# A six-block decoder on eight cores: the first parcels of weights divided anew, warm-up products on ones, and the lanes' orders merged again

## The chip, the cores and the metric

The program runs on the 8 cores of one Trainium2 chip. Each core works on its own 4 of the 32 sequences, with the same weights, and no core talks to another. The time is that of the slowest core, in device microseconds.

## The reference

Each sequence has 128 tokens of 128 channels, and a context of the same size with a mask. Six blocks follow one another, each as x = layernorm(x + block(x)):

```
x = ln(x + mamba(x))          # RMS norm, in-projection, causal conv of 4 taps, selective scan, gate, out-projection
x = ln(x + cross1(x, ctx))    # one head, masked softmax over the context
x = ln(x + choice(x))         # 8 experts, each takes its 32 best tokens
x = ln(x + linear_attn(x))    # 16 heads, elu(q)+1, elu(k)+1
x = ln(x + cross2(x, ctx))    # 16 heads of 8
x = ln(x + mixture(x))        # 6 experts, two per token
```

The change is about the first block. Its lines that matter here:

```
xn = x * rsqrt(mean(x*x) + eps) * norm_w
z, x_ssm, B, C, dt_raw = split(xn @ in_proj.T)
u = conv_b + sum_k shift(x_ssm, k) * conv_w[:, k];   xh = silu(u)
dt = softplus(dt_raw + dt_bias);   dA = exp(-exp(A_log) * dt)
h_t = h_{t-1} * dA_t + dt_t * xh_t B_t;   y_t = C_t h_t + D * xh_t
out = x + (y * silu(z)) @ out_proj.T
```

## The kernel before, in words

A core's four sequences are two lanes of two; every step of the network is written once and run for lane 0 and lane 1. Tiles are 128 partitions by 256 (two sequences side by side), matmuls are float32 into eight PSUM banks, four for each lane.

Each engine runs its own list of steps. The order in which the two lanes' steps are merged on an engine is a string in the table TURNS: "0" is lane 0's next step, "1" lane 1's, and in the string of PE a letter is a dummy product (idle, L410) of 512 columns into bank a to h, whose only use is to keep PE at work. Before, its operands are the first columns of the parcel w_shapes read as bfloat16 (dense). A step waits on semaphores for what it reads.

The weights come as eleven parcels, each one DMA of SyncE's queue, listed in PIECES. They are issued in this order, without a wait: x of lane 0, shapes, mamba, conv, x of lane 1, rows, the context of lane 0, cross, and the rest. "shapes" holds the identity, the triangular masks and the small vectors; "mamba" the first block's projections (dtT, inT and the B and C rows bc); "conv" the taps, broadcast over the partitions; "rows" the vectors broadcast over partitions, among them A_log, the decay logarithms.

The first block's beginning, by engine, with lines of the kernel before:

- VectorE: the lane's statistics (m_stats, L894 to L939), then the normed tile R (m_norm, L945), after a power by GpSimd (m_rstd, L1496). Lane 0's m_norm also makes the taps: four products w_taps = in-projection x conv taps (conv_weights, L956), which wait for mamba and conv. Then m_dt_rows (L961, L964), m_dt_one (L981 to L987) and m_dt (L970 to L1007), which first derives a few vectors from shapes and from exp(A_log).
- PE: the product of B and C rows (L403), the transpose of R (m_xt, L422), dt (L433), B-C (m_bc, L427), the taps (m_xs, L460, two halves for each of two column blocks), then m_gram, m_z, m_xhr (L489), and the segment sums m_seg (L497) with the mask strict.
- ScalarE: the copy w_gram (L1306), T with norm_w as scale (m_xt, L1326), copies of the banks (L1314; with bias convb these are u0 and u1), exp and ln of dt (L1338, L1342), tanh of u and of z (L1346, L1359), the decay rows (m_rd1, L1353) from the mask tri, and the exponentials of the segments m_l (L1364). exp and ln and tanh lie in different tables; a table load stands in the list as ACT_TABLE_LOAD.
- GpSimd: the powers, two memsets of KS (set_stack, L1509), twice x (L1525), the decay rows of the lane's first sequence (m_rd0, L1533).

The block ends with m_out on PE (L525) and the residual on VectorE (L924). The gate on PE's start is this:

```
pe.wait_ge(*loaded("mamba"))
mm(bank[1][3][:, 0:P], w_bc[:, 1, :], w_bc[:, 0, :], ...).then_inc(gram_weight, 1)
pe.wait_ge(*loaded("shapes"))
pe.wait_ge(constants, N_CONSTANTS)
```

Of the kernel before, what the change touches and what calls it, by code (L numbers as in the profile page):

```python
# [22 lines left out]
BF16 = mybir.dt.bfloat16  # L23
# [19 lines left out]
FT1 = HID1 // P  # L43
SLOTS = 6
KROWS = SLOTS * HD
PAIR = 64 + KROWS
# [12 lines left out]
PIECES = {  # L59
    "shapes": {"ident": P, "tri": P, "strict": P, "head_mask": P, "head_cols": NH, "slot_id": CAP, "before": NE1 * NE1,  # L60
               "normw": 1, "D2": NC, "convb": NC, "dtb": GB * HS, "xbq0": 1, "xbk0": 1,
               "xbq1": 1, "xbk1": 1, "bg": GB * NE1, "b1": NE1 * FT1},
    "mamba": {"dtT": 32, "inT": 4 * P, "bc": 2 * P},
    "conv": {"taps": TAPS * NC * P},
    "rows": {"A_log": HS, "xbo0": P, "lbo": P, "xbv": P, "xbo1": P},
    "cross": {"outT": NC * P, "wk0": P, "wk1": P, "wq0": P, "wo0": P},
# [68 lines left out]
TURNS = {  # L135
    "sp": "01010101",
    "pe":
        "0000001010110101001000011b0111101001100cc01cccccccc0cc01cccc011cccc1c0c01cc0100010100010000001001001"
        "0111110110101011111111010bb0fffff1hh101001hhh1001010gg0gggg01110fff1110b1bb1bb1bb01c0001000ff0ff1011"
        "1011011ddd10dd101000000100111110111111010100101000101001100001010111111",  # L140
    "dve":
        "0010100101000100011000111100010011010000100110011111111111000000011010011010111001001001000111111111"
        "00001111011010000101001101011101",
    "act":
        "0000100010101001010111110100100011110010100000101101011011101101010000111111000000000111110111101001"
        "111100001101",
    "pool": "0110000111000010111011001101100101",
}
# [15 lines left out]
def decoder(nc, x, ctx_r, ctx_t, mask, w, out):  # L164
    stack = ExitStack()

    def sb(name, shape, dt=F32):
        return stack.enter_context(nc.sbuf_tensor(name, shape, dt))

    with stack:  # L170
# [3 lines left out]
        counted = {name: per_lane(name + "_") for name in COUNTED}  # L174
        constants = semaphore("constants")
        gram_weight, gram_weight_sb = semaphore("gram_weight"), semaphore("gram_weight_sb")
# [40 lines left out]
        def loaded(part):  # L217

            return weights_in[part], 16
# [13 lines left out]
        ones_row = sb("ones_row", [32, P], BF16)  # L233
        ones = sb("ones", [P, 1])
        table = sb("table", [P, 1])
        neg_half = sb("neg_half", [P, GB])
# [91 lines left out]
        def _(sp):  # L328
# [50 lines left out]
            load_x(0)  # L379
            load_weights("shapes")  # L380
            load_weights("mamba")
            load_weights("conv")
            load_x(1)
            load_weights("rows")
            load_ctx(0)
# [13 lines left out]
        def _(pe):  # L399
            pe.wait_ge(*loaded("mamba"))  # L400
            mm, tr = pe.matmul, pe.transpose

            mm(bank[1][3][:, 0:P], w_bc[:, 1, :], w_bc[:, 0, :], start=True, stop=True).then_inc(gram_weight, 1)  # L403
            pe.wait_ge(*loaded("shapes"))
            pe.wait_ge(constants, N_CONSTANTS)

            last_read[1, 3] = gram_weight_sb, 1
            dense = wt["shapes"][:, 0:BW // 2].bitcast(BF16)

# [82 lines left out]
            def m_seg(b):  # L492

                def step(g):
                    pe.wait_ge(*at(g, f"m_rd{b}"))
                    pe.wait_ge(*at(g, "m_gram_sb"))
                    mm(bank[g][2 * b][:], strict, flat(decays(g, b)), start=True, stop=True)\  # L497
                        .then_inc(sig(f"m_seg{b}", g), 1)
                return step
# [379 lines left out]
        @block.vector  # L879
        def _(dve):  # L880
            dve.memset(ones[:], 1.0).then_inc(constants, 1)
            dve.memset(neg_half[:], -0.5).then_inc(constants, 1)
# [419 lines left out]
        def _(act):  # L1302
# [3 lines left out]
            act.activation(w_gram[:], bank[1][3][:, 0:P], ACT.Copy).then_inc(gram_weight_sb, 1)  # L1306
            act.wait_ge(*loaded("shapes"))

# [24 lines left out]
            def m_dt_exp(g):  # L1333
                if g == 0:
                    act.wait_ge(*loaded("rows"))
                    act.activation(neg_a_exp[:], piece["A_log"], ACT.Exp).then_inc(scaled, 1)
                act.wait_ge(*at(g, "m_dt_neg"))
                act.activation(sm[2][g][:, 0:GB * HS], sm[1][g][:, 0:GB * HS], ACT.Exp).then_inc(sig("m_dt_exp", g), 1)  # L1338
# [10 lines left out]
            def m_rd1(g):  # L1349

                act.wait_ge(*at(g, "m_decay"))
                for h in range(HS):
                    last = act.activation(decays(g, 1)[:, h, :], tri, ACT.Copy, scale=sm[5][g][:, HS + h:HS + h + 1])  # L1353
                last.then_inc(sig("m_rd1", g), 1)
# [135 lines left out]
        def _(pool):  # L1490
# [28 lines left out]
            def m_twice(g):  # L1519

                if g == 0:
                    pool.wait_ge(*loaded("shapes"))
                pool.wait_ge(*at(g, "m_xt_sb"))
# [4 lines left out]
            def m_rd0(g):  # L1528

                pool.wait_ge(*at(g, "m_decay"))  # L1530
                apart(pool)
# [117 lines left out]
```

## Time and profile before

| | |
|---|---|
| median of 3 runs | 156.15 us (155.97 to 156.21) |
| the profiled execution | 155.88 us |
| spans of its eight cores | 151.7 to 153.4 us, core 6 the slowest |
| granted TensorE clock, mean of a core | 0.994 to 0.998 |

The page of one of its cores, of 152.7 us:

```profile
PE 134.3 (88%) x1239; PEld 101.9 (67%) x1239; DVE 85.3 (56%) x306; ACT 74.4 (49%) x161; POOL 30.6 (20%) x50
...
PE   0079999997988999999999999999999999999960
...
DVE  3148475875867552634015766798922638244683
ACT  3015899755123158522893252435669743772200
POOL 0107527740650210022100310130000110000011
PEclk9999999999999999999999999999999999999997
DMA  5899999994182000000000000000000000000002
```

The first line has busy us, share of the span and instructions of each engine. The others cut the span into 40 slices; a digit is the busy share of a slice in tenths, for PEclk the granted clock, for DMA the mean share of the 16 DMA engines. Span is the time from a core's first instruction to its last; the execution's own time is about 2.5 us longer.

### The profile page before, as it was taken

The page shows a single profiled execution, that of the slowest core. Times are in us where ns is not written, and L with a number is a line of the kernel's source. Part 1 is how long each engine was busy: PE and PEld are TensorE (multiplying, and loading weights), DVE is VectorE, ACT ScalarE, POOL GpSimd, SP SyncE. Part 2 cuts the span into 40 slices and gives each one's busy share as a digit, 9 for nine tenths or more (in the row PEclk, how much of TensorE's full clock was granted, in tenths as well). Part 3 has the DMA queues.
Part 4 walks back from the last instruction along what each step waited for, and adds up shares of the span by engine and source line. Part 5 has one row for each costly group of instructions (what it writes and reads, how often), then busy time and mean ns, then how long its engine had stood idle before and what let it go on. Part 6 is the DMA issues. An engine that isn't in the chain of part 4 may idle for free.

```text
span 152.7 us, 3187 instructions; the slowest of 8 cores (151.7 to 153.4 us)
## 1 busy us (share of the span) xinstructions
PE 134.3 (88%) x1239; PEld 101.9 (67%) x1239; DVE 85.3 (56%) x306; ACT 74.4 (49%) x161; POOL 30.6 (20%) x50
## 2 busy tenths in 40 slices
PE   0079999997988999999999999999999999999960
PEld 0068875735634699889998478565446579889960
DVE  3148475875867552634015766798922638244683
ACT  3015899755123158522893252435669743772200
POOL 0107527740650210022100310130000110000011
PEclk9999999999999999999999999999999999999997
DMA  5899999994182000000000000000000000000002
GB/s 103 226 217 312 322 327 322 362 307 143 52 200 58 4 0 0 4 2 4 0 0 4 0 2 4 0 0 2 6 4 4 0 0 0 4 0 2 0 0 69
DMA packets 5046, 11.71 MB, mean 77 GB/s; under 512 B 546, under 2 KB 3560, under 8 KB 4648
## 3 DMA queue, kind: packets, MB, share of 16 engines
q1 hardware_dynamic: 5032, 11.52, 25.3%
q8 instruction: 9, 0.15, 0.4%
q14 instruction: 5, 0.04, 0.1%
HBM read 10.44 MB, written 1.05 MB: 75 GB/s over the span
## 4 chain that ended last, share of the span: by engine, by line
PE 62%; DVE 15%; ACT 11%; issue 4%; DMA 4%; SPq 1%; POOLq 0%; POOL 0%; DVEq 0%; ACTq 0%
PE bank L619 7%; PE bank L830 7%; PE bank L849 6%; PE bank L415 5%; PE bank L422 4%; DMA w_mamba<-in_w_mamba 4%; PE bank L638 4%; DVE sm L889 4%; PE bank L427 3%; PE bank L717 3%; PE bank L440 3%; PE bank L460 3%; PE bank L782 2%; DVE small L1113 2%; PE bank L433 2%
## 5 line engine op out<-in xcount | busy, mean ns | idle before, releaser
L1503 POOL TENSOR_TENSOR sm<-mv,neg_half 128x2 f32<-128x2 f32 x12 | 8.4, 696 | 75.6 <-DVE mv L897 75.6
L415 PE MATMUL bank<-w_shapes 128*128 128x512 bf16 x63 | 17.8, 381 | 0.0
L619 PEld LDWEIGHTS bank<-A,w_choice 128*128 128x128 f32 x128 | 15.1, 192 | 0.4 <-DVE A L1132 0.3
L619 PE MATMUL bank<-A,w_choice 128*128 128x64 f32 x128 | 15.2, 272 | 0.1
L1467 ACT ACTIVATE HF<-bank,w_shapes 128x256 f32<-128x256 f32 x24 | 9.9, 474 | 8.3 <-PE bank L830 5.3
L1314 ACT ACTIVATE A<-bank 128x256 f32<-128x256 f32 (+1 forms) x14 | 5.3, 382 | 15.4 <-PE bank L638 4.9
L889 DVE TENSOR_REDUCE sm<-bank 128x4 f32<-128x512 f32 (+2 forms) x20 | 11.1, 601 | 2.6 <-PE bank L433 2.1
L830 PE MATMUL bank<-T,w_mixture 128*128 128x256 f32 x48 | 12.0, 385 | 0.1
L849 PEld LDWEIGHTS bank<-w_mixture,HF 128*128 128x128 f32 x96 | 11.5, 192 | 0.2
L849 PE MATMUL bank<-w_mixture,HF 128*128 128x128 f32 x96 | 11.6, 276 | 0.0
L913 DVE TENSOR_SCALAR X<-R,mv,sm 128x128 f32<-128x128 f32 x24 | 7.5, 354 | 5.8 <-POOL sm L1503 5.7
L830 PEld LDWEIGHTS bank<-T,w_mixture 128*128 128x128 f32 x48 | 8.5, 190 | 1.4 <-ACT HF L1467 0.5
L460 PE MATMUL bank<-T,w_taps 128*128 128x256 f32 (+3 forms) x32 | 9.2, 427 | 0.0
L1314 ACT ACTIVATE T<-bank 128x256 f32<-128x256 f32 x10 | 3.8, 381 | 10.8 <-PE bank L422 10.8
L1282 DVE SCALAR_TENSOR_TENSOR R<-bank,sm,R 128x128 f32<-128x128 f32 x24 | 7.0, 343 | 3.7 <-PE bank L849 3.4
L460 PEld LDWEIGHTS bank<-T,w_taps 128*128 128x128 f32 x32 | 7.0, 225 | 1.6 <-issue 0.5
L415 PEld LDWEIGHTS bank<-w_shapes 128*128 128x128 bf16 x63 | 5.7, 101 | 3.6 <-issue 0.6
L638 PE MATMUL bank<-w_choice_down,HID 128*32 128x128 f32 x256 | 7.8, 274 | 0.0
L403 PE MATMUL bank<-w_mamba 128*128 128x128 f32 x2 | 0.8, 501 | 7.9 <-DMA w_mamba<-in_w_mamba 7.9
L638 PEld LDWEIGHTS bank<-w_choice_down,HID 128*32 128x32 f32 x256 | 6.7, 110 | 0.2
L1399 ACT ACTIVATE HID<-bank 128x512 f32<-128x512 f32 x8 | 4.7, 597 | 4.2 <-PE bank L619 4.2
L894 DVE BATCH_NORM_STATS2 st<-R 128x6 f32<-128x128 f32 x24 | 5.8, 285 | 0.5
(219 smaller groups left out, 264.8 us busy)
## 6 DMA issues: line engine op xcount, KB each, us to landing
w_choice<-in_w_choice SPq DMA_DIRECT2D x1, 2064.0 KB, 15.2
w_choice_down<-in_w_choice_down SPq DMA_DIRECT2D x1, 2048.0 KB, 20.4
w_mixture<-in_w_mixture SPq DMA_DIRECT2D x1, 1552.0 KB, 26.0
KS<-k_parts SPq DMA_DIRECT2D x4, 192.0 KB, 3.9
w_select<-in_w_select SPq DMA_DIRECT2D x1, 672.0 KB, 21.8
w_conv<-in_w_conv SPq DMA_DIRECT2D x1, 512.0 KB, 7.6
k_parts<-KPART SPq DMA_DIRECT2D x4, 128.0 KB, 3.4
w_mamba<-in_w_mamba SPq DMA_DIRECT2D x1, 400.0 KB, 6.2
```

The costliest lines, as they stand in the source:

```text
L415: mm(bank[g][k][:], dense[:, 0:P], dense, start=True, stop=True)
L460: last = mm(xs[:, :, ago:], w_taps[:, TAPS - 1 - ago, c * P:(c + 1) * P], T[g][:, :, :P - ago], start=(ago == 0), stop=(ago == TAPS - 1), ...
L619: last = mm(bank[g][1 - p % 2][:, spot:spot + SLOT], w1[:, e, f * P:(f + 1) * P], tokens, start=True, stop=True, skip_group_check=True)
L638: last = mm(bank[g][3 - half][32 * q:32 * q + 32, b * P:(b + 1) * P], HID[g][:, 2 * half + q // 2, spot:spot + CAP], w2[:, 4 * half + q, f ...
L830: last = mm(bank[g][e % 2][:, f * W:(f + 1) * W], we1[:, e, f * P:(f + 1) * P], flat(T[g]), start=True, stop=True)
L849: last = mm(bank[g][3 - e % 2][:, b * P:(b + 1) * P], HFW[g][:, e % 4, f * W + b * P:f * W + (b + 1) * P], we2[:, e, f, :], start=(f == 0) ...
L889: return dve.tensor_reduce(out_, in_, AX.X, op, negate=negate)
L913: dve.tensor_scalar(X[g][:, b, :], R[g][:, b, :], mv[g][:, b, 0:1], sm[6][g][:, b:b + 1], ALU.subtract, ALU.mult).then_inc(sig(f"n{n}_row{ ...
L1282: last = dve.scalar_tensor_tensor(R[g][:, b, :], bank[g][3 - e % 2][:, b * P:(b + 1) * P], sm[6][g][:, b * NE1 + e:b * NE1 + e + 1], R[g][ ...
L1314: act.activation(dst(g), bank[g][k][0:rows, 0:cols], ACT.Identity if bias is not None else ACT.Copy, scale=scale, **kw).then_inc(sig(step, ...
L1467: act.activation(HFW[g][:, e % 4, f * W:(f + 1) * W], bank[g][e % 2][:, f * W:(f + 1) * W], ACT.Gelu, bias=piece["b1"][:, FT1 * e + f:FT1 ...
L1503: pool.tensor_tensor(sm[6][g][:, 0:GB], mv[g][:, :, 1], neg_half[:], ALU.pow)\
```

## The change

Parcels. A new parcel "first" (431 columns) is issued right after x of lane 0: from shapes the identity, norm_w, dt_bias and the conv bias, from mamba dtT and bc, from rows A_log, now spread over the partitions on the host. "mamba" keeps inT alone (512 columns instead of 800). "shapes" (498 instead of 637) moves behind x of lane 1. The waits follow: ScalarE and PE begin on "first"; the steps that read tri or strict (m_rd0, m_rd1, m_seg) wait for "shapes" themselves. exp(A_log) moves from lane 0's m_dt_exp to ScalarE's beginning, ahead of T.

Dummies. VectorE's first instruction sets a tile warm to ones (128 x 256 float32, read as bfloat16). PE begins with 13 products on it, which wait for that alone, and all later dummies read it too.

Orders. The TURNS of all engines are new, at the beginning above all, with swaps also in the first experts and in the last mixture; PE's string has 66 dummies instead of 63.

```
 PIECES = {
+    "first": {"ident": P, "normw": 1, "dtb": GB * HS, "A_log": HS, "convb": NC, "dtT": 32, "bc": 2 * P},
-    "shapes": {"ident": P, "tri": P, "strict": P, ..., "normw": 1, "D2": NC, "convb": NC, "dtb": GB * HS, ...},
+    "shapes": {"tri": P, "strict": P, ..., "D2": NC, ...},
-    "mamba": {"dtT": 32, "inT": 4 * P, "bc": 2 * P},
+    "mamba": {"inT": 4 * P},
-    "rows": {"A_log": HS, "xbo0": P, "lbo": P, "xbv": P, "xbo1": P},
+    "rows": {"xbo0": P, "lbo": P, "xbv": P, "xbo1": P},
...
-    "sp": "01010101",
+    "sp": "11000101",
-        "0000001010110101001000011b0111101001100cc01cccccccc0cc01cccc011cccc1c0c01cc0100010100010000001001001"
+        "0000000010f11010101000011h011a10101011010cc01cccccccc0cc01cccc011cccc1c0c01cc010001001000100000001g1"
...
             load_x(0)
-            load_weights("shapes")
+            load_weights("first")
             load_weights("mamba")
             load_weights("conv")
             load_x(1)
+            load_weights("shapes")
             load_weights("rows")
...
-            pe.wait_ge(*loaded("mamba"))
+            dense = warm[:].bitcast(BF16)
+            pe.wait_ge(warm_set, 1)
+            for _ in range(WARMUP):
+                mm(bank[1][0][:], dense[:, 0:P], dense, start=True, stop=True)
+            pe.wait_ge(*loaded("first"))
             mm(bank[1][3][:, 0:P], w_bc[:, 1, :], w_bc[:, 0, :], start=True, stop=True).then_inc(gram_weight, 1)
-            pe.wait_ge(*loaded("shapes"))
             pe.wait_ge(constants, N_CONSTANTS)
...
             def m_seg(b):
                 def step(g):
+                    pe.wait_ge(*loaded("shapes"))
...
+            dve.memset(warm[:], TWO_ONES).then_inc(warm_set, 1)
...
-            act.wait_ge(*loaded("shapes"))
+            act.wait_ge(*loaded("first"))
+            act.activation(neg_a_exp[:], piece["A_log"], ACT.Exp).then_inc(scaled, 1)
...
             def m_dt_exp(g):
-                if g == 0:
-                    act.wait_ge(*loaded("rows"))
-                    act.activation(neg_a_exp[:], piece["A_log"], ACT.Exp).then_inc(scaled, 1)
...
             def m_rd1(g):
+                act.wait_ge(*loaded("shapes"))
...
             def m_twice(g):
-                if g == 0:
-                    pool.wait_ge(*loaded("shapes"))
...
             def m_rd0(g):
+                pool.wait_ge(*loaded("shapes"))
```

PE's list from its start, before (bank01 is bank 1 of lane 0; R and T are the normed and the transposed tile):

```order
L403 MATMUL bank13<-w_mamba 128x128
L422 MATMUL bank00<-w_shapes,R0 128x128 x2
L433 MATMUL bank03<-w_mamba,T0 128x4 x2
L427 MATMUL bank00<-T0,w_gram 128x256
L460 MATMUL bank01<-T0,w_taps 128x256
L460 MATMUL bank01<-T0,w_taps 128x2x127
L460 MATMUL bank01<-T0,w_taps 128x2x126
L460 MATMUL bank01<-T0,w_taps 128x2x125
L460 MATMUL bank02<-T0,w_taps 128x256
L460 MATMUL bank02<-T0,w_taps 128x2x127
L422 MATMUL bank10<-w_shapes,R1 128x128 x2
L460 MATMUL bank02<-T0,w_taps 128x2x126
```

and now:

```order
L410 MATMUL bank10<-warm 128x512 x13
L412 MATMUL bank13<-w_first 128x128
L429 MATMUL bank00<-w_first,R0 128x128 x2
L440 MATMUL bank03<-w_first,T0 128x4 x2
L434 MATMUL bank00<-T0,w_gram 128x256
L467 MATMUL bank01<-T0,w_taps 128x256
L467 MATMUL bank01<-T0,w_taps 128x2x127
L467 MATMUL bank01<-T0,w_taps 128x2x126
L467 MATMUL bank01<-T0,w_taps 128x2x125
L467 MATMUL bank02<-T0,w_taps 128x256
L467 MATMUL bank02<-T0,w_taps 128x2x127
L467 MATMUL bank02<-T0,w_taps 128x2x126
```

Thirteen dummies stand ahead, B-C reads w_first, and lane 1's transpose (bank10<-…,R1) no longer stands between the taps of lane 0.

VectorE's list from lane 0's normed rows R0, before:

```order
L945 TENSOR_SCALAR R0<-A47_0,sm6_0 128x128 x2
L956 TENSOR_TENSOR w_taps<-w_mamba,w_conv 128x256 x4
L894 BN_STATS st9_1<-A47_1 128x6 x2
L897 BN_AGGR mv1<-st9_1 128x2 x2
L936 TENSOR_TENSOR sm0_1<-mv1 128x2
L939 SCALAR_TENSOR_TENSOR sm7_1<-mv1,sm0_1 128x2
L961 TENSOR_TENSOR sm0_0<-bank03,w_shapes 128x8
L964 SCALAR_TENSOR_TENSOR sm1_0<-sm0_0 128x8
L945 TENSOR_SCALAR R1<-A47_1,sm6_1 128x128 x2
L981 TENSOR_SCALAR sm3_0<-sm2_0 128x8
```

and now:

```order
L954 TENSOR_SCALAR R0<-A47_0,sm6_0 128x128 x2
L965 TENSOR_TENSOR w_taps<-w_mamba,w_conv 128x256 x4
L970 TENSOR_TENSOR sm0_0<-bank03,w_first 128x8
L973 SCALAR_TENSOR_TENSOR sm1_0<-sm0_0 128x8
L903 BN_STATS st9_1<-A47_1 128x6 x2
L906 BN_AGGR mv1<-st9_1 128x2 x2
L945 TENSOR_TENSOR sm0_1<-mv1 128x2
L948 SCALAR_TENSOR_TENSOR sm7_1<-mv1,sm0_1 128x2
L990 TENSOR_SCALAR sm3_0<-sm2_0 128x8
L993 TENSOR_SCALAR sm4_0<-sm3_0 128x8
L996 RECIPROCAL sm5_0<-sm4_0 128x8
```

Lane 0's dt (L970, L973; before L961, L964) has moved ahead of lane 1's statistics, and m_dt_one (L990 to L996) ahead of lane 1's normed rows R1.

ScalarE's list from T of lane 0, before:

```order
L1326 ACTIVATE T0<-bank00,w_shapes 128x256
L1314 ACTIVATE A03_0<-bank00 128x256
L1336 ACTIVATE neg_a_exp<-w_rows 128x4
L1338 ACTIVATE sm2_0<-sm1_0 128x8
L1342 ACT_TABLE_LOAD
L1342 ACTIVATE sm1_0<-sm3_0 128x8
L1326 ACTIVATE T1<-bank10,w_shapes 128x256
L1314 ACTIVATE A47_0<-bank01,w_shapes 128x256
L1314 ACTIVATE A47_0<-bank02,w_shapes 128x256
L1346 ACT_TABLE_LOAD
L1346 ACTIVATE HF_0<-A47_0 128x512
L1314 ACTIVATE A03_1<-bank10 128x256
```

and now:

```order
L1317 ACTIVATE neg_a_exp<-w_first 128x4
L1336 ACTIVATE T0<-bank00,w_first 128x256
L1324 ACTIVATE A03_0<-bank00 128x256
L1345 ACTIVATE sm2_0<-sm1_0 128x8
L1349 ACT_TABLE_LOAD
L1349 ACTIVATE sm1_0<-sm3_0 128x8
L1324 ACTIVATE A47_0<-bank01,w_first 128x256
L1324 ACTIVATE A47_0<-bank02,w_first 128x256
L1353 ACT_TABLE_LOAD
L1353 ACTIVATE HF_0<-A47_0 128x512
L1336 ACTIVATE T1<-bank10,w_first 128x256
```

exp(A_log) stands ahead of T0, and T of lane 1 behind lane 0's u (A47_0) and its tanh (HF_0).

## Rows read from the trace of the kernel before

**Rows 1.** Cores: span in us and mean granted TensorE clock.

```profile
core 0: 151.7 us, clock 0.994
...
core 6: 153.4 us, clock 0.995
```

**Rows 2.** Chain that ended last, core 6: start us, length us, what.

```profile
1.19 0.41 SPq L345
1.64 6.66 DMA w_mamba<-in_w_mamba
...
9.66 0.48 ACT T L1326
10.19 1.02 PE bank L433 x4
...
12.26 4.12 PE bank L460 x12
...
24.75 0.61 ACT HF L1364
...
29.40 1.16 PE bank L525 x8
...
86.33 1.08 PE bank L415 x5
```

**Rows 3.** The same view of core 0.

```profile
1.63 5.37 DMA w_mamba<-in_w_mamba
...
27.75 1.16 PE bank L525 x8
```

**Rows 4.** The same view of core 1.

```profile
3.05 11.77 DMA w_rows<-in_w_rows
```

**Rows 5.** Taps on PE, 12 to 13 and 18.7 to 19.5 us: ns min/median/max, starts.

```profile
L460 PE MATMUL bank<-T,w_taps x3: 632/634/634, 12.1 to 12.9; 128*128 128x256 f32 x2, 128*128 128x254 f32 x1
...
L460 PE MATMUL bank<-T,w_taps x4: 377/378/379, 18.7 to 19.3; 128*128 128x256 f32 x2, 128*128 128x254 f32 x2
```

**Rows 6.** Timeline of VectorE: start us, us, instruction [idle before <-releaser].

```profile
2.86 0.49 DVE L894 BATCH_NORM_STATS2 st<-A 128x6 f32<-128x128 f32 x2 [1.77 <-DMA A<-in_x]
...
4.84 0.48 DVE L945 TENSOR_SCALAR R<-A,sm 128x128 f32<-128x128 f32 x2 [0.88 <-POOL sm L1496]
9.70 1.43 DVE L956 TENSOR_TENSOR w_taps<-w_mamba,w_conv 128x256 f32<-128x256 f32 x4 [4.38 <-DMA w_conv<-in_w_conv]
...
12.95 1.89 DVE L945 TENSOR_SCALAR R<-A,sm 128x128 f32<-128x128 f32 x2 [0.52 <-POOL sm L1496]
```

**Rows 7.** DMA issues, core 6: parcel, KB, us from issue to landing.

```profile
w_conv<-in_w_conv SPq DMA_DIRECT2D x1, 512.0 KB, 7.5
...
w_shapes<-in_w_shapes SPq DMA_DIRECT2D x1, 318.5 KB, 4.4
w_rows<-in_w_rows SPq DMA_DIRECT2D x1, 258.0 KB, 8.4
```

**Rows 8.** The same view of core 1.

```profile
w_conv<-in_w_conv SPq DMA_DIRECT2D x1, 512.0 KB, 8.7
...
w_mamba<-in_w_mamba SPq DMA_DIRECT2D x1, 400.0 KB, 6.2
```

**Rows 9.** Timeline of GpSimd.

```profile
12.86 1.84 POOL L1509 MEMSET KS<- 128x1024 f32 x2
```

**Rows 10.** Timeline of ScalarE.

```profile
17.98 1.28 ACT L1346 ACT_TABLE_LOAD   x1
19.27 0.63 ACT L1346 ACTIVATE HF<-A 128x512 f32<-128x512 f32 x1
...
20.07 1.26 ACT L1353 ACTIVATE PT<-w_shapes,sm 128x128 f32<-128x128 f32 x4
```

**Rows 11.** Stretches of the end: length, busy per engine, PEclk, DMA share, GB/s.

```profile
148.00:150.00 2.00, 0.25 (x3) 0.06 (x1) 1.83 (x9) 0.00 (x0) 0.70 (x2) 1.00 0.00 0
...
151.00:152.00 1.00, 0.00 (x0) 0.00 (x0) 0.06 (x1) 0.00 (x0) 0.00 (x0) 0.91 0.47 137
```

More of the change, by code:

```diff
@@ L44 @@
 SLOTS = 6
+WARMUP = 13
 KROWS = SLOTS * HD
@@ L59 @@
 PIECES = {
-    "shapes": {"ident": P, "tri": P, "strict": P, "head_mask": P, "head_cols": NH, "slot_id": CAP, "before": NE1 * NE1,
-               "normw": 1, "D2": NC, "convb": NC, "dtb": GB * HS, "xbq0": 1, "xbk0": 1,
+    "first": {"ident": P, "normw": 1, "dtb": GB * HS, "A_log": HS, "convb": NC, "dtT": 32,
+              "bc": 2 * P},
+    "shapes": {"tri": P, "strict": P, "head_mask": P, "head_cols": NH, "slot_id": CAP, "before": NE1 * NE1,
+               "D2": NC,  "xbq0": 1, "xbk0": 1,
                "xbq1": 1, "xbk1": 1, "bg": GB * NE1, "b1": NE1 * FT1},
-    "mamba": {"dtT": 32, "inT": 4 * P, "bc": 2 * P},
+    "mamba": {"inT": 4 * P},
     "conv": {"taps": TAPS * NC * P},
-    "rows": {"A_log": HS, "xbo0": P, "lbo": P, "xbv": P, "xbo1": P},
+    "rows": {"xbo0": P, "lbo": P, "xbv": P, "xbo1": P},
     "cross": {"outT": NC * P, "wk0": P, "wk1": P, "wq0": P, "wo0": P},
@@ L135 @@
 TURNS = {
-    "sp": "01010101",
+    "sp": "11000101",
     "pe":
-        "0000001010110101001000011b0111101001100cc01cccccccc0cc01cccc011cccc1c0c01cc0100010100010000001001001"
-        "0111110110101011111111010bb0fffff1hh101001hhh1001010gg0gggg01110fff1110b1bb1bb1bb01c0001000ff0ff1011"
-        "1011011ddd10dd101000000100111110111111010100101000101001100001010111111",
+        "0000000010f11010101000011h011a10101011010cc01cccccccc0cc01cccc011cccc1c0c01cc010001001000100000001g1"
+        "0010111110110110011111111010bb0fffff1hh101001hhh1001010gg0gggg01110fff1110b1bb1bb1bb01c0001000ff0ff1"
+        "0111011011ddd10dd101000000100111110111101110110001100100100010001010111111",
     "dve":
-        "0010100101000100011000111100010011010000100110011111111111000000011010011010111001001001000111111111"
-        "00001111011010000101001101011101",
+        "0001010001001001010011011010010011010000100110011111111111000000011010010110111001001001000111111111"
+        "00001111010101010001010101011101",
     "act":
-        "0000100010101001010111110100100011110010100000101101011011101101010000111111000000000111110111101001"
-        "111100001101",
-    "pool": "0110000111000010111011001101100101",
+        "0000000100111000011111010101100011110010010000101110011011101101010000111111000000000111110111101010"
+        "111001100011",
+    "pool": "0101001010000110111011001101100101",
 }
@@ L174, in decoder @@
         counted = {name: per_lane(name + "_") for name in COUNTED}
-        constants = semaphore("constants")
+        constants, warm_set = semaphore("constants"), semaphore("warm_set")
         gram_weight, gram_weight_sb = semaphore("gram_weight"), semaphore("gram_weight_sb")
@@ L234, in decoder @@
         ones = sb("ones", [P, 1])
+        warm = sb("warm", [P, BW // 2])
         table = sb("table", [P, 1])
@@ L399, in _ @@
         def _(pe):
-            pe.wait_ge(*loaded("mamba"))
             mm, tr = pe.matmul, pe.transpose
+            dense = warm[:].bitcast(BF16)
[3 more added lines that the diff above has]
+            pe.wait_ge(*loaded("first"))
             mm(bank[1][3][:, 0:P], w_bc[:, 1, :], w_bc[:, 0, :], start=True, stop=True).then_inc(gram_weight, 1)
-            pe.wait_ge(*loaded("shapes"))
             pe.wait_ge(constants, N_CONSTANTS)
             last_read[1, 3] = gram_weight_sb, 1
-            dense = wt["shapes"][:, 0:BW // 2].bitcast(BF16)
             def idle(spot):
@@ L1607 @@
         "dtT": padded(f["L0_attn_in_proj_w"].T[:, 6 * P:]),
-        "A_log": f["L0_attn_A_log"], "xbo0": f["L0_xattn_bo"], "lbo": f["L1_attn_b_out"],
+        "A_log": np.tile(f["L0_attn_A_log"], (P, 1)), "xbo0": f["L0_xattn_bo"], "lbo": f["L1_attn_b_out"],
         "xbv": f["L1_xattn_bv"], "xbo1": f["L1_xattn_bo"],
```

## The prediction

> **What bounds the kernel now.** I read the cores first [rows 1]. Core 6 is the slowest, 153.4 us of span; the execution took 155.88, so 2.5 us lie around the span. The median of the three runs is 156.15, 0.27 above this execution; a measurement of this kernel can tell about 0.2% (0.3 us) from no change. The sum below is made against 155.88 and then moved by 0.27.
>
> Next the chain that ended last, for its beginning [rows 2]. On core 6 nothing of the model's arithmetic but lane 0's norm runs until w_mamba has landed: its load lasts from 1.64 to 8.30. Then lane 0's transposed tile T (ACT, 9.66), the taps (PE, 12.26 to 16.38), ScalarE's row of functions with the exponentials of the segments at 24.75, and lane 0's output projection at 29.40. The reader should see that 8.3 us pass before PE's first product, and that PE and then ScalarE are the line from there.
>
> How much of a gain in the first microseconds reaches the end? Core 0 answers that: its w_mamba lands 1.3 us earlier (1.63 + 5.37 = 7.00), its output projection starts at 27.75, 1.65 before core 6's [rows 3], and its span is 1.7 us shorter [rows 1]. So what is won here is kept to the end, as long as no new wait takes it. And what bounds differs by core: core 1 waited for another parcel, w_rows, with the decay logarithms, until 3.05 + 11.77 = 14.82 [rows 4]. The time is that of the slowest core, so a change must serve all of these.
>
> The clock: the granted-clock column reads 1.00 from the start, so the early level has to be read off the steps. The taps' instructions start about 0.43 us apart at 12 us and take 634 ns; like ones at 18.7 us start 0.2 apart and take 378 [rows 5]. That is the lower level, 1.2 GHz, against 2.4. The 12 tap instructions in 4.12 us [rows 2] are some 7 of 0.43 and 5 of 0.216, so the clock rose near 15.1: 6.8 us after PE's first product at 8.34 and 4.9 after its unbroken work began at 10.19.
>
> **The parcels.** A column of a parcel is 128 x 4 bytes, half a KB. Before: x 128, shapes 318.5, mamba 400, conv 512 KB. They landed at 2.86 (what ended VectorE's first wait [rows 6]), 1.19 + 4.4 = 5.6 [rows 2, 7], 8.3, and about 9.6 (VectorE's products of the taps start at 9.70, ended by this load [rows 6]). Now: x 128, first 215.5, mamba 256, conv 512. First is complete after 343.5 KB; on the line from 128 KB at 2.86 to 446.5 KB at 5.6 that is 4.7 us. Conv is complete after 1111.5 KB instead of 1358.5. On the line from 846.5 KB at 8.3 to 1358.5 at 9.6 this is 8.97; in proportion over all bytes after x it is 8.25. The line is the nearer row, since it is the end of the stream; 8.25 stays as the low end. Core 1's mamba came at 1.6 + 6.2 = 7.8 and its conv 8.7 us after its issue at 2.1, at 10.8 [rows 8]; the same line puts it near 9.35 there, the high end. The slowest core decides, so I take 9.1, and work the steps out at 8.97. The parcel shapes (tri, strict) now lands after x of lane 1, near 10.1, and is first needed at 14.4, below; rows no longer gates anyone early. Both cost nothing; if shapes were four microseconds late, VectorE's first read of D2 and all behind it would wait.
>
> **The warm-up.** VectorE sets a 128x256 tile; GpSimd's memsets of four times that take 0.92 each [rows 9], so 0.1 to 0.9, and I take 0.4: the dummies start at 1.3. A dummy steps by 0.216 at the upper level (1.08 for 5 [rows 2]) and, as the taps, by 0.43 at the lower; 13 end by 6.9 at the latest. With the rise 4.9 us after the start, at 6.2, they end at 6.6; with 6.8, at 8.1, they end at 6.9 and the next products are slow. Lane 0's normed tile is there at 5.3 [rows 6], first at 4.7, so the dummies, not the data, gate the B-C product: a loss of at most 1.6 us on that branch, but the branch has slack, as follows. From w_mamba to T were 1.36 us, four steps of it slow; now 0.9, plus 0.1 for the exponential of A_log ahead of T on ScalarE: T at 7.5, 2.1 earlier than now. From T's start to the first tap, 12.1 [rows 5], were 2.4 with eight slow steps in them; now 1.4, and PE stands before the taps at 8.9.
>
> **From the taps on.** The first weight of the taps comes 0.1 + 0.45 after conv, at 9.5 [rows 6]: conv is now what PE waits for, 0.6 us. Sixteen instructions at 0.216 end at 13.0, without lane 1's turn among them. VectorE: four products to 10.4, dt's bias and minimum to 10.8, lane 1's statistics 1.1 to 11.8, GpSimd's power, 0.88 with its hand-overs [rows 6], to 12.6. Lane 1's two rows then run beside the two memsets of KS as they did before, 1.89 instead of 0.48 us [rows 6, 9], to 14.4; the decays are ready at 15.5, a microsecond earlier than now. ScalarE: exp of dt at 11.05, table load of 1.28, ln at 12.6, the two u at 12.7 and 13.2, load, tanh at 15.0 against 19.27 [rows 10]; T of lane 1 at 15.5, the decay rows 1.26, tanh of z at 17.05, B-C of lane 1, exp of lane 1's dt at 17.85, load, ln at 19.4, load, and the segments at 20.9 against 24.75: 3.85 us earlier. The projection of lane 0 follows at 25.5 against 29.40. Lane 1's products fill PE behind it, and its own projection moves by as much.
>
> Here a rule of the Trainium skill speaks against the change. The trace: PE's last product ends at 148.25, and the clock falls only within 151 to 152 [rows 11], after some three microseconds without any. Between the dummies and the taps PE now idles twice, 0.5 and 0.6 us, far less. The page "TensorE: Matmul & The Clock Gate", section "A second HAM failure mode: psum-queue depth-cycling", has a kernel whose PE rests briefly again and again between groups of products and swings between the two clocks. By the rows the sum stands; by that rule the taps run slow once more, which is a rival below.
>
> **Further on.** From lane 0's next projection the order is that of before but for a few swaps. In the experts ScalarE now copies lane 0's turned weights ahead of lane 1's exponentials: between nothing and the 0.63 of a function over a whole bank [rows 10]. PE's order has two quarters of the down products moved ahead of that wait to cover it; I take 0.2. In the last mixture lane 0's gelu is put ahead of lane 1's tanh; PE would meet its result at about the same time: zero, at most 0.3 either way. SyncE now sends lane 1's key parts first; lane 0's stack waits for them, but is read much later. Three more dummies in the order stand where PE waits anyway: zero; if the waits they fill go, 0.216 each.
>
> **Sum.** -3.9 at the projection, +0.15 for conv at 9.1 instead of 8.97, +0.2 in the experts: -3.55, so 152.33 for the profiled execution and **152.6** against the median. Its own range: conv at 8.25 to 9.4 gives 151.6 to 152.9; with 0.3 either way for the new order, 151.3 to 153.2.
>
> **Rivals.**
> - The clock has not risen when the taps come, on at least one of eight cores. For: rises came up to 6.8 us after PE's start, and the dummies last 5.6. Price: taps begin near 10.4, rise at about 8.6 + 4.9 = 13.5, they end near 15.5 instead of 13.0: 2.4 us. Time 155.0, chance 0.09.
> - The clock falls back between the dummies and the taps (the rule above). Falling near 9.5 and rising 4.9 later, the taps end near 15.4: the same 155.0. Against: the fall in [rows 11] came after a much longer rest. Chance 0.06.
> - The parcels come no earlier, since what delays them is not their bytes: conv at 10.7 on the slowest core, as now on core 1. Everything from VectorE's products on shifts one for one, +1.6: 154.2, chance 0.11. For: w_rows landed 3.4 us later on core 1 than on core 6 (11.77 against 8.4 from issue [rows 4, 7]) at equal bytes.
> - The other side, slower: the same place, but one core's conv lands after 12.6. Behind the four tap products on VectorE now stand lane 0's dt, lane 1's statistics and norm, so each microsecond beyond 12.6 is lost whole. At 13.3: 156.8. For: such a delay did befall core 1's w_rows; against: conv came at 9.6 and 10.8 on the two cores shown, and 247 KB fewer are ahead of it. Chance 0.05.
> - The change does not do what it says: the early gain is eaten by waits between the lanes before the experts. Time 156.1, chance 0.03.
>
> **Numbers.** My forecast has 0.66. The range, 151.2 to 155.0, takes in its own range, the late parcels and half of the two clock rivals. Faster by over 0.2%: 0.66 + 0.11 + 0.14 = 0.91; within 0.2%: 0.04; slower: 0.05.
>
> **What would show it.** Right: PE busy with dummies from about 1.3 to 6.6; tap instructions stepping 0.22 from the first; PE's wait before the taps put down to VectorE's products, and VectorE's to w_conv near 9; the tanh of lane 0 near 15.0, the segments' exponentials near 20.9, the projection near 25.5, and the same distance to the end as before. Wrong: tap steps of 0.43; conv landing after 10; a projection gained whose gain shrinks by 60 us (a wait on lane 1's exponentials) or by 140 us.

## The result and the profile after

The change made the kernel faster: the ratio of its time to that of the kernel before is **0.9852, 95% interval 0.9828 to 0.9875**, which on the median of 156.15 us is 153.8. A second measurement, of the same kernel beside the experiments, gave 0.9852 (0.9805 to 0.9900). The first ratio rests on two executions of the changed kernel (153.73 and 153.90), the second on three. The profiled execution took 153.73 us and is the one read below. Left out of all comparisons here are executions in which some cores had a mean clock near 0.82 over their whole span, and seven others (one of e3_oldorder, two of e4_convlate, four of e5_alogrows at 156.6 to 157.8) that took over 1.5% more than the fastest of their kernel or had one die over 1% behind the other at a lower clock.

The cores of that execution; before, the slowest span was 153.4 and the clocks lay between 0.994 and 0.998 [rows 1]:

```profile
core 0: 149.9 us, clock 0.992
core 1: 151.9 us, clock 0.983
core 2: 151.5 us, clock 0.987
core 3: 149.4 us, clock 0.994
core 4: 148.8 us, clock 0.997
core 5: 149.8 us, clock 0.996
core 6: 149.2 us, clock 0.995
core 7: 149.0 us, clock 0.991
```

Six cores end at 148.8 to 149.9; cores 1 and 2 stand at least 1.6 us behind them, with the two lowest clocks. Two lines of the page of core 1, the slowest, in 40 slices of 3.8 us:

```profile
PE   6969699999987999999999999999999999999960
...
PEclk9987999999999999999999999999999999999997
```

PE is busy from the first slice on, with the dummies on ones, and PEclk has a dip in slices 3 and 4, between 7.6 and 15.2 us. Stretches of core 1 and then of core 6 show where (length, then busy us of PE, PEld, DVE, ACT, POOL with instructions, then PEclk, DMA share, GB/s):

```profile
10.00:11.00 1.00, 0.88 (x2) 0.79 (x3) 1.00 (x5) 0.00 (x0) 0.00 (x0) 0.56 0.87 229
11.00:12.00 1.00, 1.00 (x4) 0.74 (x4) 0.93 (x8) 0.60 (x2) 0.00 (x0) 0.50 1.13 223
12.00:13.00 1.00, 1.00 (x4) 0.84 (x3) 0.78 (x5) 0.99 (x2) 0.57 (x1) 0.50 1.09 319
13.00:14.00 1.00, 1.00 (x5) 0.87 (x4) 0.84 (x2) 0.31 (x2) 1.00 (x3) 0.73 1.03 328
```

```profile
10.00:11.00 1.00, 1.00 (x7) 0.88 (x6) 0.94 (x7) 0.59 (x2) 0.00 (x0) 1.00 0.79 140
11.00:12.00 1.00, 1.00 (x6) 0.89 (x5) 0.79 (x5) 0.99 (x2) 0.55 (x1) 1.00 0.84 181
```

On core 1 the granted clock is at 0.50, the lower level of 1.2 GHz, during the taps: x4 counted in a microsecond where core 6 has x6 or x7, and a median of 629 ns for a tap instruction up to 12.9 us where core 6 has 376. The shares lost in its four stretches are 0.44 + 0.50 + 0.50 + 0.27 = 1.71 us of work at the upper level. What PE had done until then, on core 1 (in brackets the idle time before a group and what ended it) and on core 0, whose clock stayed:

```profile
1.19 5.69 PE L410 MATMUL bank<-warm 128*128 128x512 bf16 x13 [1.19 <-DVE warm L889]
...
7.93 0.61 PE L440 MATMUL bank<-w_first,T 128*128 128x4 f32 x4 [0.61 <-ACT T L1336]
...
10.12 5.35 PE L467 MATMUL bank<-T,w_taps 128*128 128x256 f32 x16 [1.05 <-DVE w_taps L965]
```

```profile
7.08 0.61 PE L440 MATMUL bank<-w_first,T 128*128 128x4 f32 x4 [0.56 <-ACT T L1336]
...
9.79 3.68 PE L467 MATMUL bank<-T,w_taps 128*128 128x256 f32 x16 [1.56 <-DVE w_taps L965]
```

Dummies until 6.9, a rest of 0.61 us ahead of the dt projection, a rest of 1.05 ahead of the taps. Before, the taps met the lower level too, with the rise still to come [rows 5]; now the clock is up at 9 (the four dt products take 0.61 on all eight cores, 1.02 before [rows 2]) and falls back. The chains of core 1 and core 6, in the pieces that answer to [rows 2, 3]:

```profile
2.10 7.43 DMA w_conv<-in_w_conv
10.12 5.37 PE bank L467 x16
...
27.94 1.17 PE bank L533 x8
```

```profile
2.11 6.44 DMA w_conv<-in_w_conv
...
8.65 0.44 DVE w_taps L965
...
9.13 3.69 PE bank L467 x16
...
12.85 0.47 ACT A L1324
...
13.34 1.28 ACT L1353
...
14.64 0.63 ACT HF L1353
```

The load that heads the chain is w_conv in place of w_mamba or w_rows [rows 2, 4]. The taps take 3.69 on core 6 and 5.37 on core 1. ScalarE on core 6, the exponentials of the segments, beside the 24.75 of [rows 2]; the tanh in the chain above, 14.64, stands beside the 19.27 of [rows 10]:

```profile
20.48 1.09 ACT L1372 ACTIVATE HF<-bank 128x512 f32<-128x512 f32 x2
```

Lane 0's projection starts at 25.28 on core 6 (29.40 before) and at 27.94 on core 1. From there to the span's end it is 149.2 - 25.28 = 123.9 and 151.9 - 27.94 = 124.0; before, on core 6, 153.4 - 29.40 = 124.0.

### The profile page after: what moved, and what is told of

The parts are those of the page before. It is cut to its first block, busy times and chain, and to the rows that moved or that the text cites. A ratio compares the mean times of both kernels' runs of the same rounds, so it can differ in the third digit from the quotient of the medians.

```text
span 151.9 us, 3222 instructions; the slowest of 8 cores (148.8 to 151.9 us)
## 1 busy us (share of the span) xinstructions
PE 139.1 (92%) x1255; PEld 103.4 (68%) x1255; DVE 85.1 (56%) x307; ACT 74.1 (49%) x161; POOL 29.6 (19%) x50
## 3 DMA queue, kind: packets, MB, share of 16 engines
HBM read 10.44 MB, written 1.05 MB: 76 GB/s over the span
## 4 chain that ended last, share of the span: by engine, by line
PE 66%; DVE 15%; issue 5%; DMA 5%; ACT 4%; SPq 1%; POOLq 0%; DVEq 0%; POOL 0%
PE bank L627 9%; PE bank L838 7%; PE bank L857 6%; PE bank L467 5%; PE bank L422 5%; DMA w_conv<-in_w_conv 5%; PE bank L429 4%; DVE sm L898 3%; PE bank L646 3%; PE bank L725 3%; PE bank L447 3%; PE bank L434 3%; PE bank L505 2%; PE bank L790 2%; DVE small L1122 2%
## 5 line engine op out<-in xcount | busy, mean ns | idle before, releaser
L422 PE MATMUL bank<-warm 128*128 128x512 bf16 x66 | 18.9, 381 | 0.0
L627 PE MATMUL bank<-A,w_choice 128*128 128x64 f32 x128 | 15.2, 273 | 0.1
L857 PE MATMUL bank<-w_mixture,HF 128*128 128x128 f32 x96 | 11.3, 276 | 0.0
L422 PEld LDWEIGHTS bank<-warm 128*128 128x128 bf16 x66 | 5.9, 101 | 3.7 <-issue 0.6
L410 PE MATMUL bank<-warm 128*128 128x512 bf16 x13 | 5.7, 629 | 1.2 <-DVE warm L889 1.2
## 6 DMA issues: line engine op xcount, KB each, us to landing
w_choice<-in_w_choice SPq DMA_DIRECT2D x1, 2064.0 KB, 13.7
w_choice_down<-in_w_choice_down SPq DMA_DIRECT2D x1, 2048.0 KB, 19.4
```

Source lines behind the costliest of these rows:

```text
L422: mm(bank[g][k][:], dense[:, 0:P], dense, start=True, stop=True)
L627: last = mm(bank[g][1 - p % 2][:, spot:spot + SLOT], w1[:, e, f * P:(f + 1) * P], tokens, start=True, stop=True, skip_group_check=True)
L857: last = mm(bank[g][3 - e % 2][:, b * P:(b + 1) * P], HFW[g][:, e % 4, f * W + b * P:f * W + (b + 1) * P], we2[:, e, f, :], start=(f == 0) ...
```

## The experiments

Theory: the tap weights' landing sets the beginning one for one, and on some cores PE's rests after the warm-up let the clock fall back, 1.7 us on the slowest. Rivals: the fall has nothing to do with the rests; or single parts of the change carry the gain alone.

**The rests filled.** A dummy put where PE would rest is called a filler here. e1_fill puts two dummies of lane 0 ahead of the dt projection and four ahead of the taps into PE's order; e6_filltaps only the four, e7_filldt only the two.

```diff
-        "0000000010f11010101000011h011a1...
+        "0ff00ffff0000010f11010101000011h011a1...   (e1_fill)
+        "000ffff0000010f11010101000011h011a1...     (e6_filltaps)
+        "0ff000000010f11010101000011h011a1...       (e7_filldt)
```

> TensorE gets six more dummy products of lane 0: two in its rest ahead of the dt projection, four in its rest ahead of the 16 tap products. Theory (the fall of the granted clock on cores 1 and 2 followed from TensorE's rests of 0.61 and 1.05 to 1.99 us after the warm-up): no core falls back to 1.2 GHz in the taps, the 16 products take 3.7 us on every core where they took 5.35 on cores 1 and 2, and the slowest core ends at about 150.2 where core 1 ended at 151.9; the time is about 152.2, 1.5 us under the changed kernel's 153.8. Price of the filler: cores whose tap weights land early (4 and 7) wait up to 0.4 to 0.9 us for the dummies to end, which lies under the slowest core. Rival 1 (the rests are not the cause, the fall comes on some cores whatever TensorE does there): cores still fall, 5.3 us for their taps, time 153.8. Rival 2 (the dummies delay the branch of the B-C product and the dt projection by more than the rest they fill): the softplus branch ends later and lane 0's projection on undisturbed cores moves from 16.6 us behind the first tap products of VectorE to 17.5 or more, time 153 or above.

> Of the six filler dummies only the four ahead of the taps; the rest of 0.6 us ahead of the dt projection stays. Theory (it is the long rest ahead of the taps, 1.05 to 1.99 us where the clock fell and 1.5 to 3.9 on all eight cores with late tap weights, that lets the clock go): no core falls back, or one at most; 152.0 to 152.4, ratio 0.975 to 0.978. Rival (the rests count together, the first as much as the second): one to three cores fall back, 5.3 us for their taps, 153.5.

> Of the six filler dummies only the two ahead of the dt projection; the rest of 0.4 to 2 us ahead of the taps stays. Theory (the long rest ahead of the taps lets the clock go): some cores still fall back and their taps take 5.3 us, time 153.4 to 153.9 as the changed kernel. Rival (the first rest is needed for the fall): no core falls, 152.2.

Measured: e1_fill 151.91 to 152.25 us, ratio 0.9754 (0.9713 to 0.9795); e6_filltaps 152.04 to 152.47, ratio 0.9732 (0.9670 to 0.9794). No core fell in either profile. PE of e1_fill on core 7, one of its two slowest (150.4):

```profile
5.94 0.59 PE L422 MATMUL bank<-warm 128*128 128x512 bf16 x2
6.71 0.61 PE L440 MATMUL bank<-w_first,T 128*128 128x4 f32 x4 [0.17 <-ACT T L1336]
...
7.69 1.03 PE L422 MATMUL bank<-warm 128*128 128x512 bf16 x4
10.30 3.68 PE L467 MATMUL bank<-T,w_taps 128*128 128x256 f32 x16 [1.59 <-DVE w_taps L965]
```

The dummies lie in the first rest and at the start of the second; the weights were late there, 1.59 us of rest remain, and the taps still run at 0.22 us each. So the fall hangs on the rests: taking them away, in part, takes it away, and 1.0 to 1.2% of the time with it. e7_filldt, at 0.9781 (0.9685 to 0.9877), ran at 154.2 with two cores fallen (rests of 1.86 and 2.11 ahead of the taps) and at 152.11 and 152.61 with none: its expectation was half met. The second rest alone can let the clock go; with the first filled it did so in one of these three executions, where the changed kernel shows it in all five (the two above, the three of e11_after5 below). That the filled first rest makes it rarer is likely from this, but not shown.

The row of the fall in e7_filldt, on core 6:

```profile
10.14 5.36 PE L467 MATMUL bank<-T,w_taps 128*128 128x256 f32 x16 [2.11 <-DVE w_taps L965]
```

The fillers have a price where the weights land early. In e6_filltaps four cores come to the taps only when the fillers have ended, without a rest; on core 4, its slowest, it is 16.98 from VectorE's first tap product (8.92) to lane 0's projection (25.90), against 16.63 where PE waits for the weights, and on core 2 17.45.

**A longer warm-up in place of fillers.** e10_warm17 has `WARMUP = 17` for 13.

> The changed kernel with 17 dummies on ones in the warm-up in place of 13, no other filler. Four dummies are 0.86 us at 2.4 GHz. Theory (the branch of the B-C product and the dt projection, which the warm-up holds back, has slack of the length of TensorE's rest ahead of the taps, 1.0 to 2.0 us on the cores with late tap weights): the taps of those cores start no later, the rest ahead of them is 0.1 to 1.1 us, fewer cores or none fall to 1.2 GHz, undisturbed slowest span 150.2; time 152.0 to 152.5 with no fall, up to 153.8 where one core still falls. Rival (the branch has no slack): every core's projection moves by 0.86, its distance from VectorE's first tap product from 16.6 to 17.5, and the time is 153 with no fall, 154.7 with one.

Measured: 152.27 in one execution, so there is no interval. No core fell in it. From VectorE's first tap product to the projection core 0 takes 8.84 to 25.47, 16.63, as without the four dummies: there the branch behind the warm-up had the slack. On core 2, whose dummies ended at 7.85, it had not: PE came to the taps at 9.88 without a rest, and from 8.53 to 25.93 it took 17.40, near the rival's 17.5. Core 5 took 16.75. These two are the slowest of this execution, by 0.1: the longer warm-up has used up the slack there.

**The fall again.** e11_after5 is the changed kernel itself.

> The changed kernel once more, unaltered, beside the others on the same chip: how steady the fall is. Theory (the fall depends on TensorE's rest ahead of the taps, 0.4 to 2.0 us by when a core's tap weights land, so it comes on one to three of eight cores in nearly every execution): 153.5 to 154.2, ratio 0.983 to 0.988, with one to three cores at a span of 151.5 to 152.5 and the others at 149 to 150. Rival (the falls of the first profile were a single event): most executions at 152.0 to 152.5, ratio 0.975.

Measured: 153.20, 153.77 and 154.31, ratio 0.9852 (0.9805 to 0.9900). Every one of these has one or two cores at 151.4 to 152.0 us with a clock of 0.982 to 0.987 and the others at 147.9 to 150.2. By these spans and clocks, which are those of the profiled execution's fallen cores, the fall is the rule in this kernel, on changing cores.

**Late tap weights.** e4_convlate:

```diff
-            load_weights("conv")
             load_x(1)
             load_weights("shapes")
+            load_weights("conv")
```

> The parcel of the tap weights is queued behind the second lane's x and the shapes, all else as in the changed kernel. Theory (the landing of the tap weights sets the start of the taps, and with it the end, one for one): the weights land at 10.4 to 10.8 where they landed at 8.2 to 9.5, taps, projection and span of every core stand 1.3 to 1.9 later, and the time is 155.1 to 155.7; TensorE rests longer ahead of the taps, so the clock may fall on more cores than two, which adds 1.7 us to a core that had kept it: up to 157.3. Rival (the B-C product and the dt projection, or the scan of lane 1, set the end and the tap weights have slack): projection and time within 0.3 of the changed kernel, 153.5 to 154.1.

Measured: 155.17 to 157.01, ratio 1.0005 (0.9961 to 1.0049): the whole gain is gone. VectorE's products started at 10.2 to 12.0 where they had started at 8.3 to 9.6, PE rested 1.5 to 3.9 us ahead of the taps, and the clock fell on all eight cores, on core 4 for the whole of the taps (columns as above):

```profile
12.00:14.00 2.00, 2.00 (x6) 1.56 (x6) 1.90 (x11) 1.02 (x2) 0.00 (x0) 0.50 0.97 126
14.00:16.00 2.00, 2.00 (x6) 1.67 (x5) 1.65 (x5) 1.15 (x3) 1.99 (x3) 0.50 1.01 337
16.00:18.00 2.00, 2.00 (x6) 1.57 (x5) 1.78 (x10) 0.00 (x0) 0.89 (x3) 0.53 1.14 375
```

Two costs add up: the landing itself, and 1.5 to 3.1 us of clock (from first tap product to projection 18.1 to 19.7 instead of 16.63). Without a fall, and where PE is free before the weights are there, the landing alone goes through one for one. That distance is 16.63 or 16.64 on core 6 of the changed kernel (8.65 to 25.28), on core 0 (9.31 to 25.95), on the earliest core of e7_filldt (7.13 to 23.76) and on a late one of e12_memset (10.31 to 26.95), over 3.2 us of landing.

**The parts alone.** e2_nowarm has `WARMUP = 0`; e3_oldorder has the table of turns of the kernel before for all engines; e8_parcels has both, so that parcels and decay logarithms stand alone.

> The 13 dummies on ones ahead of the first parcel are left out, all else as in the changed kernel. Theory (the warm-up is what has the clock at 2.4 GHz when the taps begin): the clock rises only after TensorE's first real work, so the 16 taps run wholly or mostly at 1.2 GHz, 0.33 to 0.43 us each, 5.3 to 6.9 us in place of 3.7 on all eight cores; lane 0's projection stands at 27.6 to 28.5 where undisturbed cores have 25.0 to 26.0, and the slowest core ends at 151.9 to 153.2: time 153.8 to 155.1. Rival (the parcels alone make the gain, the dummies on ones are worth nothing): taps of 3.7 us, projection at 25 to 26, time 152.2, below the changed kernel's since no core has a clock to lose.

> Parcels, decay logarithms and warm-up of the changed kernel, but the order of every engine as it was in the kernel before. Theory (the new order is worth about 2 us of the beginning, since in the old one the other lane's steps stand among lane 0's taps on TensorE and ahead of lane 0's activations on ScalarE): lane 0's projection on cores whose clock holds stands at 27 to 28 in place of 25.0 to 26.0, and the time is 154 to 155. Rival (the parcels alone carry the gain, the orders only follow it): projection at 25 to 26 and 153.8 as the changed kernel, or 152.2 if on top of it no core's clock falls, since lane 1's steps then fill TensorE's rests.

> The parcels and the decay logarithms alone: no warm-up, and the order of every engine as in the kernel before. Theory (the parcels are worth the earlier landing by themselves, less what a later rise of the clock takes back): tap products of VectorE at 8.3 to 9.6 and TensorE's taps within 0.5 us of them, the clock rising about 4 us after the taps start, lane 0's projection near 27.6 on the slowest core against 29.4 before: time 154.3, ratio 0.988. Rival (no part stands without the others: warm-up and order were worth 3 us each beside the other parts, and alone the parcels give nothing): time 156.0 to 157, ratio 1.00.

| parts of the change | ratio to before (95%) |
|---|---|
| parcels and logarithms (e8_parcels) | 0.9938 (0.9905 to 0.9970) |
| the same and the warm-up (e3_oldorder) | 0.9927 (0.9895 to 0.9959) |
| the same and the new order (e2_nowarm) | 0.9933 (0.9898 to 0.9969) |
| all (the change) | 0.9852 (0.9828 to 0.9875) |
| all, rests filled (e6_filltaps) | 0.9732 (0.9670 to 0.9794) |

Beside the parcels, the warm-up alone and the order alone add nothing that can be told; together they add 0.8%, and 2% with the rests filled. One reason can be read on PE, core 1 of e3_oldorder and then core 1 of e8_parcels:

```profile
9.58 2.83 PE L467 MATMUL bank<-T,w_taps 128*128 128x256 f32 x12 [0.50 <-DVE w_taps L965]
14.23 0.44 PE L429 MATMUL bank<-w_first,R 128*128 128x128 f32 x2 [1.82 <-DVE R L954]
```

```profile
9.56 4.12 PE L467 MATMUL bank<-T,w_taps 128*128 128x256 f32 x12 [0.30 <-DVE w_taps L965]
14.20 0.44 PE L429 MATMUL bank<-w_first,R 128*128 128x128 f32 x2 [0.52 <-DVE R L954]
```

In the old order lane 1's transpose (L429) stands ahead of the last four taps and waits for lane 1's rows on VectorE. Fast taps end at 12.4 and PE rests 1.82 us; slow ones end at 13.7 and it rests 0.52: lane 1's transpose begins at 14.2 in both, and from first tap product to projection both cores take 18.4. Where the twelve taps are slow from end to end the wait is gone, and a warm-up had up to a microsecond to give: 5.44 us for them and 19.4 to the projection on core 7 of e8_parcels. But in e3_oldorder the clock fell on five of the eight cores, three of them in the taps, two behind the rest of 1.8, and its slowest, core 6, has 5.44 and 19.3 again. What the old order with a warm-up and no fall would give was not run.

The new order takes that wait away, but without the warm-up its taps are slow: 5.97 us for the sixteen on core 2 of e2_nowarm, 18.0 to 19.0 to the projection over the cores. Only where both are done does it fall to 16.63. My rival for e2_nowarm (the warm-up is worth nothing) fell: it ran at 153.8 to 155.7. For e3_oldorder 154 to 155 was expected and 154.4 to 155.5 came, with the projection at 25.9 to 27.5 on the three cores that kept their clock, where 27 to 28 was expected; e8_parcels, 154.0 to 155.6, came out between its theory (154.3) and its rival, nearer the theory.

**The decay logarithms.** e5_alogrows, on e1_fill, puts A_log back into the parcel of rows:

```diff
             def m_dt_exp(g):
+                if g == 0:
+                    act.wait_ge(*loaded("rows"))
+                    act.activation(neg_a_exp[:], piece["A_log"], ACT.Exp).then_inc(scaled, 1)
```

> On the kernel with the six filler dummies (152.0, a ratio of 0.975 to the kernel before) the decay logarithms go back into the parcel of rows, and their exponential back ahead of lane 0's exponential of dt on ScalarE, with the wait for that parcel. Theory (taking this wait away was a part of the gain on every core): the rows land at 12.2 to 14.0, lane 0's exponential of dt starts there in place of 9.7 to 11.6, and ScalarE has 4.2 us from it to lane 0's tanh (a table load, ln, two rows, a second load), so tanh moves from 14.6 to 15.9 to 16.5 to 18.2, and projection and span with it: time 153.3 to 155.4, middle 154.2. Rival (the branch of dt has the slack, what sets the tanh is the end of the tap products): tanh, projection and time as with the filler alone, 152.0 within 0.4.

Measured: 154.06 to 155.56, ratio 0.9923 (0.9873 to 0.9974), against 0.9754 without it. ScalarE on core 6:

```profile
12.75 0.21 ACT L1345 ACTIVATE neg_a_exp<-w_rows 128x4 f32<-128x4 f32 x1 [4.15 <-DMA w_rows<-in_w_rows]
...
16.86 0.63 ACT L1355 ACTIVATE HF<-A 128x512 f32<-128x512 f32 x1
```

The rows land at 12.7 and lane 0's tanh comes 4.1 later, as worked out; tanh stood at 15.5 to 16.9 over the cores (expected 16.5 to 18.2, for rows at 12.2 to 14.0; they came at 11.3 to 13.1), where e1_fill had 14.6 to 15.9. From first tap product to projection core 6 takes 9.28 to 27.50, 1.6 us more than without the wait; core 0, whose rows landed at 11.3 already, loses nothing (9.47 to 26.09). The slowest core, 5, lost more: PE rested 1.02 and 1.85 us for lane 1 there, and the clock fell at 19 us. With this one wait back, all other parts and the fillers together give 0.8% where they gave 2.5.

**Beyond.** e12_memset moves the memsets of the stacks behind lane 0's decay rows on GpSimd, on e6_filltaps. e9_tanh adds two moves: the dt sums ahead of the tap products on VectorE, and a tanh of one column behind lane 0's logarithm on ScalarE.

```diff
-                m_rstd, set_stack, m_twice, m_rd0, set_values, x_kparts,
+                m_rstd, m_twice, m_rd0, set_stack, set_values, x_kparts,
```

```diff
             def m_dt_ln(g):
...
+                if g == 0:
+                    act.activation(table[:], ones[:], ACT.Tanh)
```

> On the kernel with four filler dummies, GpSimd sets the stacks of keys behind lane 0's decay rows, and nothing else: lane 1's two rows on VectorE then have no memset beside them. Theory (the memsets lengthen those rows, 1.89 us instead of 0.48, but ScalarE takes up lane 1's tile only behind lane 0's tanh, and the decays only behind that, so neither is waited for): the rows take 0.48 to 0.6, lane 0's tanh and projection stay (15.2 and 25.8 on slow cores), time 152.2 within 0.3. Rival (the rows are on the line through the decays): projection 0.5 to 1.4 earlier, time 150.8 to 151.7.

> On the kernel with four filler dummies (152.16, slowest span 149.8), three moves by which lane 0's tanh would not wait for its table any more: VectorE takes lane 0's dt sums ahead of the four products of the tap weights; ScalarE runs a tanh of one column on a spare tile behind lane 0's logarithm, so that the table (1.28 us) is loaded while TensorE is at the taps; GpSimd sets the stacks of keys behind lane 0's decay rows. Theory (from the end of the taps the line is copy 0.47, table load 1.28, tanh 0.63, so the load goes from the line, and the decays keep up as lane 1's two rows take 0.5 in place of 1.89 with no memset beside them): lane 0's tanh at 13.8 to 14.0 in place of 15.1 to 15.2 on the slow cores, projection at 24.6 in place of 25.8, time 150.9. Rival (something else is late then, lane 1's transpose or the decays): projection 25.3 or later, time 151.6 to 152.2.

Measured: e12_memset 152.15 to 153.32, ratio 0.9779 (0.9738 to 0.9820). Lane 1's two rows on VectorE took this, in place of the 1.89 of [rows 6]:

```profile
12.72 0.61 DVE L954 TENSOR_SCALAR R<-A,sm 128x128 f32<-128x128 f32 x2 [0.28 <-POOL sm L1504]
```

The distance to the projection stayed at 16.63: the lengthening was real and nobody waited for it. The slowest execution, 153.32, had its first tap products at 10.31 on two cores. By the Trainium skill (page "SBUF — State Buffer", section "SBUF: two separate sides"), VectorE and GpSimd contend for one shared pair of ports. The trace agrees that VectorE is held up: 1.89 us beside two memsets, 0.61 without; that it is the ports is not shown by it.

e9_tanh ran at 151.62 to 151.98, ratio 0.9726 (0.9683 to 0.9768). That is the lowest measured, but its interval lies over that of e6_filltaps. The distance fell to 15.7 (core 2, 9.83 to 25.52), 0.94 less, where 1.2 was expected; the time is that of the rival (151.6 to 152.2), not the 150.9 of the theory. The chain of core 2, its slowest:

```profile
12.38 0.21 ACT sm L1349
...
12.61 1.28 ACT L1351
...
13.91 0.20 ACT table L1351
14.11 0.74 ACT A L1324 x2
...
14.87 0.03 ACT HF L1355
```

Lane 0's logarithm waits at 12.38 for a sum that stands behind lane 1's statistics on VectorE, so the table is there only at 13.9, when the taps end (10.31 + 3.68). The load is off the line, but both copies of the taps' rows now stand behind it, 0.74 us where one of 0.47 stood, and the tanh of one column.

## Why the prediction came out as it did

It gave 152.6 with 151.2 to 155.0; the time was 153.8. The sign and the range held. The forecast's own range, 151.3 to 153.2, missed (its lower end should read 151.45: 8.25 is 0.85 before 9.1, not 1.0). That the wide range held is owed to the room left for late parcels and for the two clock rivals. The step that failed is "By the rows the sum stands", the clock between the dummies and the taps. I read [rows 11], a fall three microseconds after the last product, as if it said that shorter rests are safe. It showed one rest that was long enough, and no bound from below. Tap steps of 0.43 were named as a sign of being wrong; cores 1 and 2 had them.

- **The rule and the rival.** The rule of the Trainium skill that was weighed against the sum (page "TensorE: Matmul & The Clock Gate", section "A second HAM failure mode: psum-queue depth-cycling") says that short rests between groups of products can swing the clock. The trace agrees on core 1, with rests of 0.61 and 1.05 us and then 0.50 granted, and not on core 0, with 0.56 and 1.56 and no fall. The rival built on it had a chance of 0.06 and a price of 2.4 us. It came about on two of eight cores, and those set the time; the price was 5.37 - 3.69 = 1.68, as the clock was back at the upper level within 13 to 14 us, sooner than the 4.9 us after its fall that I had put down.
- **Taps' landing.** On the line of bytes 8.97, on the slowest core 9.1. Products started at 8.28 to 9.64, w_conv ended on core 1 at 2.10 + 7.43 = 9.53. PE waited for it, as said, but for up to 1.99 us, not 0.6: on cores whose clock rose early the dummies ended before the 6.6 that I had put down (core 0's dt projection at 7.08, PE free at 8.2), and the weights came up to 0.56 later than 8.97. That is the other half of the miss.
- **Warm-up.** First dummy at 1.19 (1.3 said), last ended at 6.88 on core 1 (6.6); the clock was at the upper level ahead of the taps on every core, so the rival of a late rise did not come. The branch has slack only where PE rests ahead of the taps: e10_warm17 shows it on core 0, and on core 2 that it was used up.
- **From the taps on.** Taps' end 12.82 on core 6 (13.0), tanh 14.64 (15.0), segments 20.48 (20.9), projection 25.28 (25.5); from first product to projection 16.63 (25.5 - 9.07 = 16.43).
- **To the end.** One for one: 123.9 to 124.0 from projection to end, before and after. The 0.2 put down for the experts was 0. Around the span lay 153.73 - 151.9 = 1.8 us, not 2.5: luck, which hid 0.7 us of the miss.
- **Together.** Without the fall core 1 would have had its projection at 9.64 + 16.63 = 26.27, a span of 26.27 + 123.9 = 150.2 and a time of 152.0. The runs with filled rests have 152.0 and 152.2.

The change's parts were costed one after the other and added. The runs show that order and warm-up have no prices of their own in this kernel: each alone leaves the time where the parcels had put it, within the intervals.

## What to carry to other kernels

A warm-up must reach to the work that it is for: after it, look at every rest of PE up to the first long group, on all cores, and fill it with a few dummies; here four of them, mostly in a wait, gave back 1.2% that the change had won and lost. Fill no more than the rest: what is left over delays the work itself. When one wait caps a stretch, faster work ahead of it can be worth nothing, and so can the wait's removal while the work is slow; try the two together before you drop either. And a row in which something happens after a long rest is no evidence that it does not happen after a short one.

## What the runs showed of the hardware

- The length of the last rest does not order the falls: core 1 of the changed kernel fell after 0.61 and 1.05 us, core 0 kept its clock after 0.56 and 1.56. With dummies at the start of the rest, a remaining 1.59 (e1_fill, core 7) did not let the clock go; without, all eight fell at 1.5 to 3.9 (e4_convlate). What decides between them is open.
